# Three row groups for the spreads of B, C and their product, in a two-layer selective scan followed by attention and a feed-forward block

## The edit

`spread_b` and `spread_cg` become one function `spread_bcg`, whose three products stand one after another and read three row groups: B at rows 0 to 15, C at rows 32 to 47, G at rows 64 to 79. For that the buffer `bc` and the matrix `not_first` are made taller and used at rows 64 to 79. B's product now also waits for `bc`. The bank tables and the call lists of all engines are laid out anew; the work in them is otherwise the same.

```diff
 GT = SG * LEN
-B_AT, C_AT, XM = 0, 32, 125
+B_AT, C_AT, G_AT, XM = 0, 32, 64, 125
 STEP_AT = (32, 64, 96)
...
 
 
...
-XP_BANKS = (5, 5, 7, 0, 3, 4, 2, 7)
-S_BANKS = ((7, 4, 2), (1, 0, 5), (3, 2, 6), (1, 6, 2), (6, 2, 4), (6, 3, 5), (0, 5, 4), (3, 5, 2))
-B_BANKS = (7, 0, 7, 0, 4, 7, 2, 0)
...
-B_BANKS = (7, 0, 7, 0, 4, 7, 2, 0)
-G_BANKS = (4, 5, 4, 5, 5, 6, 4, 3)
-C_BANKS = (2, 1, 3, 7, 7, 3, 1, 4)
...
+B_BANKS = (5, 1, 6, 1, 3, 4, 4, 7)
+G_BANKS = (2, 7, 3, 5, 1, 2, 5, 0)
+C_BANKS = (4, 5, 1, 3, 5, 3, 0, 6)
...
-        not_first = sb("not_first", [NS, P])
+        not_first = sb("not_first", [G_AT + NS, P])
...
-        bc = sb("bc", [NS, 2, GT])
+        bc = sb("bc", [G_AT + NS, 2, GT])
...
-            def spread_b(j):
+            def spread_bcg(j):
                 pe.wait_ge(dbl_ready, j + 1)
+                pe.wait_ge(bc_ready, j + 1)
                 nc.tensor.matmul(bank[:, B_BANKS[j], :], picked0[B_AT:B_AT + NS, :], dbl[B_AT:B_AT + NS, j % 2, :],
                                  start=True, stop=True).then_inc(b_ready, 1)
-
-            def spread_cg(j):
-                pe.wait_ge(dbl_ready, j + 1)
-                pe.wait_ge(bc_ready, j + 1)
                 nc.tensor.matmul(bank[:, C_BANKS[j], :], picked0[C_AT:C_AT + NS, :], dbl[C_AT:C_AT + NS, j % 2, :],
                                  start=True, stop=True).then_inc(c_ready, 1)
-                nc.tensor.matmul(bank[:, G_BANKS[j], :], not_first[:, :], bc[:, j % 2, :],
+                nc.tensor.matmul(bank[:, G_BANKS[j], :], not_first[G_AT:G_AT + NS, :], bc[G_AT:G_AT + NS, j % 2, :],
                                  start=True, stop=True).then_inc(g_ready, 1)
 
...
@@ TensorE's list
-            pe.wait_ge(bc_ready, 1)
-            project_x(1)
             pe.wait_ge(bc_ready, 2)
-            pe.wait_ge(conv[0], 9)
             pe.wait_ge(conv[1], 9)
             pe.wait_ge(dbl_ready, 2)
             project_steps(1)
-            pe.wait_ge(delta_ready, 1)
-            spread_b(0)
             pe.wait_ge(delta_ready, 3)
-            spread_cg(0)
+            spread_bcg(0)
             pe.wait_ge(conv[2], 9)
             count_short(0)
-            states_pe(0)
             pe.wait_ge(bx_ready, 3)
+            pe.wait_ge(flag_ready, 1)
             project_in(2, 2)
+            pe.wait_ge(t_ready, 3)
+            turn_in(3, 0)
...
             pe.wait_ge(sz_ready, 21)
-            count_short(5)
+            count_short(6)
             pe.wait_ge(sz_ready, 22)
-            count_short(6)
-            pe.wait_ge(conv[1], 24)
             project_x(7)
-            states_pe(5)
+            states_pe(6)
+            pe.wait_ge(bx_ready, 21)
             pe.wait_ge(conv[2], 24)
-            turn_x(0)
-            pe.wait_ge(bx_ready, 21)
-            pe.wait_ge(flag_ready, 7)
-            pe.wait_ge(p_done, 18)
             project_steps(7)
             pe.wait_ge(x_out, 2)
             project_qk(0, 0)
-            states_pe(6)
             pe.wait_ge(bc_ready, 8)
+            pe.wait_ge(t_ready, 21)
+            project_qk(0, 1)
             pe.wait_ge(k_out, 1)
-            project_qk(0, 1)
-            pe.wait_ge(t_ready, 21)
             project_out(5, 0)
+            pe.wait_ge(p_done, 21)
...
@@ VectorE
-            nc.vector.memset(not_first[0:1, :], 0.0).then_inc(prep, 1)
+            nc.vector.memset(not_first[G_AT:G_AT + 1, :], 0.0).then_inc(prep, 1)
...
-                nc.vector.tensor_tensor(bc[:, j % 2, :], dbl[B_AT:B_AT + NS, j % 2, :],
+                nc.vector.tensor_tensor(bc[G_AT:G_AT + NS, j % 2, :], dbl[B_AT:B_AT + NS, j % 2, :],
```

More of the change, by code:

```diff
@@ L59 @@
[L59 to L68, removed]
@@ new lines @@
+O_BANKS = ((4, 2), (2, 3), (4, 7), (0, 6), (6, 3), (7, 0), (0, 3), (3, 5))
+WSUM_BANK = 0
+TX_BANKS = ((3, 7), (7, 2), (4, 2), (3, 1))
+Q_BANKS = ((3, 2), (1, 5), (7, 3), (7, 0))
+K_BANKS = ((7, 5), (7, 2), (6, 0), (5, 1))
+V_BANKS = ((3, 5), (0, 3), (4, 5), (5, 3))
+SC_BANKS = ((1, 2, 7), (0, 6, 3), (5, 4, 1), (3, 5, 4), (6, 7, 2), (0, 4, 3), (1, 5, 6), (1, 5, 6), (2, 7, 1),
+    (6, 0, 3), (4, 5, 2), (4, 1, 5), (6, 1, 5), (3, 2, 4), (3, 2, 4), (1, 5, 3))
+PV_BANKS = (2, 1, 3, 2, 2, 0, 0, 4, 6, 0, 1, 6, 7, 1, 2, 1)
@@ L743, in _ @@
             scale(6)
+            first_tap(5, 1)
+            first_tap(5, 2)
+            take_xt(6, 0)
+            take_xt(6, 1)
+            states_act(3)
             silus()
@@ L958, in _ @@
+            round_hidden(3)
+            silu_gate(7)
             square_scores(15)
-            round_input(9)
-            round_hidden(4)
             take_attention(12)
             take_attention(13)
-            silu_gate(7)
+            round_input(8)
+            round_input(9)
             take_sums(14)
+            take_sums(15)
+            take_input(8)
+            round_hidden(4)
+            round_hidden(5)
+            take_input(9)
+            round_hidden(6)
+            take_attention(14)
@@ L1552, in _ @@
             project_v(1)
+            pe.wait_ge(q_out, 6)
+            turn_input(0)
+            pe.wait_ge(q_out, 8)
+            turn_input(1)
+            pe.wait_ge(h_att, 3)
+            pe.wait_ge(k_out, 4)
+            scores(4)
             pe.wait_ge(attn_ready, 4)
-            pe.wait_ge(k_out, 3)
-            pe.wait_ge(q_out, 6)
-            scores(4)
-            pe.wait_ge(h_att, 3)
+            pe.wait_ge(v_out, 4)
             scores(5)
+            pe.wait_ge(qxt_ready, 2)
             pe.wait_ge(sq_ready, 13)
-            pe.wait_ge(v_out, 4)
@@ L1591, in _ @@
+            turn_attention(5)
+            pe.wait_ge(sg_ready, 1)
+            project_out(7, 0)
+            pe.wait_ge(sg_ready, 2)
+            project_out(7, 1)
+            pe.wait_ge(att_out, 5)
+            project(4)
+            pe.wait_ge(att_out, 6)
+            project(5)
+            pe.wait_ge(y_done, 2)
+            project_qk(2, 0)
+            pe.wait_ge(h_added, 15)
             pe.wait_ge(nm_out, 7)
-            turn_attention(5)
-            pe.wait_ge(h_added, 15)
-            project_up(1, 1)
+            project_qk(2, 1)
@@ L1630, in _ @@
             pe.wait_ge(sq_ready, 26)
+            turn_sums(6)
+            pe.wait_ge(sq_ready, 27)
+            turn_sums(7)
+            pe.wait_ge(sq_ready, 28)
             values(8)
-            project_up(2, 1)
-            pe.wait_ge(sq_ready, 28)
+            pe.wait_ge(sq_ready, 29)
             values(9)
-            project(6)
+            pe.wait_ge(attn_ready, 7)
+            turn_attention(6)
+            turn_attention(7)
             pe.wait_ge(sq_ready, 32)
@@ L1638, in _ @@
             pe.wait_ge(sq_ready, 33)
-            values(10)
+            project(6)
+            turn_input(2)
+            pe.wait_ge(att_out, 8)
+            project(7)
             pe.wait_ge(nm_out, 9)
@@ new lines, in _ @@
+            pe.wait_ge(h_att, 8)
+            pe.wait_ge(sq_ready, 35)
+            turn_x(3)
+            pe.wait_ge(sq_ready, 36)
+            project_up(2, 1)
+            pe.wait_ge(attn_ready, 9)
+            project_up(2, 0)
+            project_up(3, 1)
+            turn_attention(8)
+            pe.wait_ge(x_out, 7)
+            turn_attention(9)
+            pe.wait_ge(x_out, 8)
+            values(10)
+            project(8)
+            pe.wait_ge(sg_ready, 3)
+            project_up(3, 0)
@@ new lines, in _ @@
+            pe.wait_ge(qxt_ready, 5)
+            project_up(4, 1)
+            project_up(4, 0)
+            pe.wait_ge(y_done, 3)
+            project(9)
+            turn_input(5)
+            pe.wait_ge(h_att, 9)
+            turn_input(6)
+            pe.wait_ge(sg_ready, 4)
+            pe.wait_ge(y_done, 4)
+            project_qk(3, 0)
+            pe.wait_ge(h_att, 10)
+            values(11)
+            pe.wait_ge(sg_ready, 5)
+            project_up(5, 1)
+            pe.wait_ge(nm_out, 11)
@@ L1658, in _ @@
+            project_up(5, 0)
+            pe.wait_ge(y_done, 5)
+            project_up(6, 1)
+            project_up(6, 0)
+            turn_hidden(0)
+            pe.wait_ge(q_out, 14)
+            turn_sums(10)
+            pe.wait_ge(sg_ready, 6)
+            turn_hidden(1)
+            pe.wait_ge(sg_ready, 7)
+            pe.wait_ge(y_done, 6)
+            project_qk(3, 1)
             pe.wait_ge(nm_out, 12)
             turn_sums(11)
-            pe.wait_ge(y_done, 3)
-            project(8)
@@ L1725, in _ @@
-            turn_hidden(2)
-            pe.wait_ge(h_out, 1)
+            pe.wait_ge(yt_ready, 1)
+            turn_input(7)
+            pe.wait_ge(q_out, 16)
+            turn_attention(10)
+            turn_attention(11)
+            pe.wait_ge(yt_ready, 2)
+            project_down(0)
+            pe.wait_ge(k_out, 8)
+            pe.wait_ge(v_out, 7)
+            scores(12)
+            pe.wait_ge(h_out, 1)
+            pe.wait_ge(qxt_ready, 8)
+            pe.wait_ge(v_out, 8)
+            scores(13)
@@ L1727, in _ @@
+            pe.wait_ge(att_out, 11)
+            turn_hidden(2)
```

(214 more changed lines are left out.)

1364 lines of the change are left out of this document (583 added, 781 removed).

## The program it belongs to

```python
def _mamba_block(x, in_proj_w, conv_w, conv_b, x_proj_w, dt_proj_w, dt_proj_b, A_log, D, out_proj_w):
    xz = x @ in_proj_w
    xr, res = jnp.split(xz, 2, axis=-1)
    ...
    xr = jax.nn.silu(jnp.swapaxes(xc + conv_b[:, None], 1, 2))
    A = -jnp.exp(A_log)
    x_dbl = xr @ x_proj_w
    dt, Bm, Cm = jnp.split(x_dbl, [DT_RANK, DT_RANK + D_STATE], axis=-1)
    delta = jax.nn.softplus(dt @ dt_proj_w + dt_proj_b)
    y = _selective_scan(xr, delta, A, Bm, Cm, D)   # h = exp(delta A) h + delta B u;  y = sum over n of h C, + u D
    return y * jax.nn.silu(res) @ out_proj_w
```

## The kernel as it stood

| what | value |
|---|---|
| time, median of 3 | 353.76 us (352.7 to 354.34) |
| profiled execution | 353.34 us, span 351.5 us |
| TensorE (PE) busy | 299.7 us, 85% |
| VectorE (DVE) busy | 289.5 us, 82% |
| ScalarE (ACT) busy | 295.5 us, 84% |
| GpSimd (POOL) busy | 199.5 us, 57% |

### Profiler output for the unedited kernel

One profiled execution on the slowest core, in us unless ns is written; L12 is line 12 of the kernel. 1 busy time (PEld: TensorE's weight loads), 2 busy tenths in 40 slices (PEclk: granted clock), 3 DMA queues, 4 the chain that ended last, 5 costly groups with the idle time before them and its releaser, 6 DMA issues.

```text
span 351.5 us, 6267 instructions
## 1 busy us (share of the span) xinstructions
PE 299.7 (85%) x1714; PEld 166.7 (47%) x1714; DVE 289.5 (82%) x741; ACT 295.5 (84%) x624; POOL 199.5 (57%) x190
## 2 busy tenths in 40 slices
PE   0099997798788997896998899999999999999675
PEld 0033431235234463333662338585785783777343
DVE  3037899998889999999999998998446789679985
ACT  2339999889868899999996698954986999999996
POOL 6753017785877974954958669739100506415770
PEclk9999998599679999997999699999999999999989
DMA  6896000000000000000000000000000000000013
GB/s 158 127 263 122 1 0 2 0 1 2 2 0 1 1 2 0 1 1 2 1 0 1 3 0 1 6 0 2 1 3 2 2 1 3 0 14 24 1 35 114
DMA packets 7135, 7.88 MB, mean 22 GB/s; under 512 B 1643, under 2 KB 6138, under 8 KB 7098
## 3 DMA queue, kind: packets, MB, share of 16 engines
q1 hardware_dynamic: 5464, 5.71, 5.1%
q0 software_dynamic: 768, 1.57, 3.8%
q10 hardware_dynamic: 866, 0.17, 0.2%
HBM read 5.87 MB, written 1.57 MB: 21 GB/s over the span
## 4 chain that ended last, share of the span: by engine, by line
PE 62%; ACT 17%; issue 9%; DVE 7%; POOL 2%; DMA 1%; PEld 0%; DVEq 0%; ACTq 0%; PEldq 0%; POOLq 0%
PE bank L1053 11%; PE bank L1135 6%; PE bank L1059 5%; PE bank L1185 5%; PE bank L1154 4%; PE bank L1234 4%; PE bank L1198 3%; PE bank L1068 3%; PE bank L1220 3%; PE bank L1157 2%; PE bank L1042 2%; PE bank L1206 2%; PE bank L1075 2%; ACT pair L338 1%; ACT dl L346 1%
## 5 line engine op out<-in xcount | busy, mean ns | idle before, releaser
L1053 PE MATMUL bank<-ring,win 128*128 128x512 f32 x96 | 52.7, 676 | 5.2 <-issue 2.5
L2192 DVE SCALAR_TENSOR_TENSOR pair<-bank,cw,pair 128x500 f32<-128x500 f32 (+2 forms) x72 | 50.8, 736 | 4.6 <-ACT pair L338 2.6
L1894 POOL TENSOR_TENSOR arena<-arena 128x512 f32<-128x512 f32 x24 | 35.2, 1475 | 32.7 <-DVE arena L2241 19.1
L1876 POOL TENSOR_TENSOR arena<-arena,dl 128x512 f32<-128x512 f32 x24 | 30.9, 1306 | 14.9 <-DVE dl L2184 14.8
L1135 PE MATMUL bank<-wout,pair 128*128 128x192 f32 x192 | 35.1, 340 | 1.4 <-DVE arena L2216 0.9
L1135 PEld LDWEIGHTS bank<-wout,pair 128*128 128x128 f32 x192 | 32.4, 197 | 6.3 <-issue 3.8
L1888 POOL TENSOR_TENSOR pair<-pair,arena 128x512 f32<-128x512 f32 x24 | 34.2, 1454 | 0.0
L1903 POOL TENSOR_TENSOR most<-ms,half 128x1 f32<-128x1 f32 x16 | 8.7, 553 | 44.8 <-DVE ms L2370 44.7
L1053 PEld LDWEIGHTS bank<-ring,win 128*128 128x128 f32 x96 | 17.8, 206 | 32.7 <-issue 22.2
L1882 POOL TENSOR_TENSOR du<-dl,pair 128x512 f32<-128x512 f32 x24 | 30.9, 1309 | 1.1 <-DVE dmin L2201 1.0
L2222 DVE TENSOR_TENSOR_SCAN arena<-arena 128x512 f32<-128x512 f32 x24 | 30.1, 1261 | 0.6 <-ACT arena L393 0.4
(11 more groups left out here) (176 smaller groups left out, 827.7 us busy)
## 6 DMA issues: line engine op xcount, KB each, us to landing
out<-h SPq DMA_DIRECT2D x16, 96.0 KB, 1.6
win<-in_w SPq DMA_DIRECT2D x2, 384.0 KB
arena<-ffn_in_t SPq DMA_DIRECT2D x1, 768.0 KB, 7.1
wout<-out_w SPq DMA_DIRECT2D x2, 288.0 KB, 3.4
win_rest<-in_w SPq DMA_DIRECT2D x2, 192.0 KB
arena<-ffn_out_t SPq DMA_DIRECT2D x1, 384.0 KB, 9.7
wa<-w_qkv SPq DMA_DIRECT2D x1, 384.0 KB
h<-emb,idx POOLq DMA_INDIRECT x16, 5.3
```

Source lines behind the costliest of these rows:

```text
L1053: nc.tensor.matmul(bank[:, IN_BANKS[j][m], :], win[:, j // NG, m * P:(m + 1) * P], xtr[:, j % 2, i, :], start=True, stop=False)
L1876: nc.gpsimd.tensor_tensor(relu_s[:, c, :], relu_s[:, c, :], dl[:, j % NG, c, :], ALU.subtract).then_inc(rest_done, 1)
L1894: nc.gpsimd.tensor_tensor(yv[:, c, :], yv[:, c, :], bx[:, c, :], ALU.add).then_inc(yv_done, 1)
L2192: nc.vector.scalar_tensor_tensor(acc, seqs(bank[:, IN_BANKS[j][c], :])[:, :, 0:LEN - tap], cw[:, j // NG, c, TAPS - 1 - tap:TAPS - tap], a ...
```

## Expected

It took VectorE as fullest from 50 to 200 us and TensorE as the limit from about 200 us. It summed 353.8 - 2.3 (spreads) - 0.3 (work pulled ahead) to 351.2 us, range 345.5 to 356.5.

## Timing with the edit

Run time went up by 1.8%.

The changed kernel takes 359.8 us (median of 4, 359.7 to 360.21), against 353.23 us before: 1.0179 times, 95% interval 1.0145 to 1.0212. By the ratio it is slower by 6.3 us, outside the range that was given. The profiled execution took 359.71 us, its span is 357.8 us. One execution in this document, of 370.04 us, was slow (over 1.5% above the fastest of its kernel) and is left out of the time and ratio of its kernel, the changed one without the third row group, whose trace is of that execution.

The account below looks back on a forecast made before the run.

Parts of the forecast that it names:

- The saving on TensorE: All eight chunks: the B, C and G spreads in three row groups take about 10.8 us, so TensorE loses 9.9 us.
- Its share in the time: Before 200 us most only lengthens TensorE's idle time; 1.1 us credited there, 1.24 us for the eighth chunk, 2.3 us together.
- the new order: All engines' queues rewritten: perhaps 0.3 us gained from work pulled ahead; each long wait closed or opened, some tenths to 2 us.
- B's later coming: B's spread waits for VectorE's product B times C, which takes back one of two chain spreads, 1.05 and 1.12 us.
- the move of G's rows: G's operands move to other partitions, at no cost.
- The rival named in the prediction: Before 200 us VectorE idles 0.7 us more per chunk, 5.6 us added against 2.3 saved: 357 us; slower given 0.28.

## Looking back

### Why the prediction was wrong

**The saving on TensorE was right.** The prediction took B, C and G in three row groups to need no more time than C and G did. The spreads' busy time fell from 9.9 + 10.8 us to about 11 us. The Trainium skill, page "TensorE: Matmul & The Clock Gate", section "Measured speedup vs the span model", has small products in different row groups running together, with 3.07 times for four; here the three of chunk 6 start within 0.04 us of each other and each takes 0.69 us or less, so the trace agrees that they run together.

**Its share in the time was mis-sized.** The prediction let 2.3 of the 9.9 us count, since VectorE is busy for 28.7 to 29.5 of 30 us in most stretches before 200 us. (It also called all engines nearly full there, but GpSimd worked 20.8 of 30 us in 110:140.) Putting G back into B's row group, with everything else left alone, cost 5.6 us in the changed kernel, and 4.9 us for six chunks in the old order. So a nearly full VectorE did not hide TensorE's work: in the old order the x projection of chunk 7 ended at 210.3 instead of 206.4 us. That a result which comes later from TensorE holds up the next chunk's chain through VectorE, ScalarE and GpSimd is a reading of the lists, and no run parts it.

**What joining and the new order cost was the step that failed.** The prediction charged B's later coming with about 1.1 us, gave the new order a gain of 0.3 us and the move of G's rows nothing. The measured outcome is a sum of two: with the third row group taken out of the changed kernel it was 1.0338 times the kernel before (1.0293 to 1.0384), so the new lists, banks and joined places cost 3.4%, 12 us, and the third row group pays 5.6 us of it back; 6.3 us remain. That is the main cause: where the calls stand and wait, not what the products take. How the 12 us are shared between joining and the new lists and banks isn't shown. With the old lists kept and six of the eight spreads joined, the kernel was just as slow (359.1 us, 1.0195, and 1.0335 without the third row group), so joining costs as much even where little else is moved, and the new lists did not win it back. In the old lists the cost shows as a wait: VectorE waited 6.8 us for B, in three waits of up to 3.8 us, where it had waited 0.3 us. In the new lists that wait is 0.7 us, and the loss has another form, told below. With three spreads joined, those with the two old places at most 1.7 us apart, it was 1.0031 (0.9999 to 1.0063): no loss and no gain. Moving G's rows alone was 1.0035 (1.0013 to 1.0057), some 1 us.

**The rival named in the prediction had the side, not the form.** It had VectorE idle 0.7 us more in each chunk and 357 us. In the changed kernel VectorE is hardly more idle: up to the last convolution of chunk 7 (the last of the eight chunks) it has been idle for 31.7 us against 30.6, but busy for 172.2 us against 165.4. The 6.7 us more are mostly work that stands ahead of that convolution and stood behind it before: four normalisations of the attention input (2.9 us), one multiplication by C (0.7) and one skip (0.6); and instructions that took longer, the check of the decay 1.6 us in all and the scans 0.6. So the last x projection ended at 209.4 instead of 202.7 us. From there TensorE is full (45.0 of 45 us in 235:280), and the delay of 6.7 us is carried to the end, where 6.3 us are left. In every kernel traced, the stretch from there to the end took 148.0 to 150.2 us.

**What stays open** is which place of the lists carries how much. The accounting above is from the two traces. When the normalisations were put behind the convolutions, with the projections ordered as before, the last convolution came 3.4 us and the x projection 2.3 us earlier in the fastest execution, but the median time was 358.55 us, the ratio 1.0178 against 1.0179. When a wait of 4.75 us on TensorE at 159 us was taken away by an earlier product, the kernel became slower (363.26 us). Single repairs did not find the 12 us. Neither the new lists and banks with the spreads kept apart nor the new banks alone were tried, nor joined spreads in a full layout of another kind.

**TensorE's clock is a part, not the cause.** The mean granted clock was 0.928 against 0.947, and the output projection took 40.3 instead of 35.1 us, with 40 instead of 9 of its 192 instructions at the lower of the clock's two levels. But filling TensorE's idle time with products that nothing needs brought the mean clock to 0.951 and one half of an output projection from 4.18 to 2.12 us, and the kernel took 360.33 us all the same: what it gained ended in a wait for VectorE. Only where the lower level fell on an x projection did the filling help: 363.26 to 361.26 us, in the kernel whose product of B and C for chunk 5 stood earlier in VectorE's list.

### What to carry to other kernels

When products are joined to run side by side, ask what each consumer does at the moment when its operand used to come: the joined group comes when the last of its operands is ready, and an engine that works through a fixed list waits at the first one (here, in the old lists, 6.8 us for products of about 1.2 us each). Price a new layout of the lists as a term of its own, with a range at least as wide as the saving; taking the saving back out of the new kernel by one constant shows both terms apart. A wait that is removed on one engine is no gain until the next wait on the same path has been read.

### What the runs showed of the hardware

TensorE's granted clock fell to its lower level after idle time, and a wait that was removed brought a longer such spell further on: with the product of B and C for chunk 5 moved forward and the output projection of chunk 3 done 8.4 us earlier by it, TensorE was idle for 6.0 us in one piece, the spell there was 10.2 us (from 165.2) instead of 6.8 (from 160.8), and the x projection, most of it in that spell, took 4.67 us instead of 2.81. With 64 idle products in the idle stretches it took 2.81 us, and the whole kernel 0.8% less.

Some short VectorE instructions took several times as long beside GpSimd. The whole groups in the changed kernel (busy us, mean ns of one):

```profile
L2286 DVE TENSOR_SCALAR ring<-h,mv,rstd 128x192 f32<-128x192 f32 x16 | 6.8, 459 | 0.0
L2181 DVE CUSTOM_DVE_ANT_0 short<-enough,dmin 128x3 f32<-128x3 f32 x8 | 4.0, 494 | 0.5 <-issue 0.4
```

and the same two before:

```profile
L2313 DVE TENSOR_SCALAR ring<-h,mv,rstd 128x192 f32<-128x192 f32 x16 | 5.2, 371 | 1.5 <-POOL rstd L1899 1.5
L2208 DVE CUSTOM_DVE_ANT_0 short<-enough,dmin 128x3 f32<-128x3 f32 x8 | 2.3, 297 | 0.0
```

The instruction on three columns takes 0.14 to 0.16 us alone and up to 1.32 us; a normalisation 0.37 and up to 1.33; a scan 1.21 and up to 1.95. Nearly all of these long ones lie beside a GpSimd instruction for their whole length or nearly, as in the 2.35 us for three normalisations at 199.23 us (one scan of 1.38 us, in the kernel before, lies beside one for 0.3 us only). More telling is how they end. Six of the sixteen checks on three columns, in the two traces, took 0.20 us or more, and each ended 0.02 us after a GpSimd instruction did. Two of them in the changed kernel, with that instruction:

```profile
176.11 0.75 DVE L2181 CUSTOM_DVE_ANT_0 short<-enough,dmin 128x3 f32<-128x3 f32 x1
175.57 1.27 POOL L1861 TENSOR_TENSOR pair<-pair,arena 128x512 f32<-128x512 f32 x1
227.29 1.30 DVE L2181 CUSTOM_DVE_ANT_0 short<-enough,dmin 128x3 f32<-128x3 f32 x1
227.30 1.27 POOL L1855 TENSOR_TENSOR du<-dl,pair 128x512 f32<-128x512 f32 x1
```

When the second of these began, the GpSimd instruction before the one shown was still running. Others beside GpSimd took no longer than alone. By the Trainium skill, page "SBUF — State Buffer", section "SBUF: two separate sides", the two engines share a pair of ports, and when a VectorE instruction with two inputs in SBUF meets a GpSimd instruction that reads SBUF, the first to start holds the pair for its whole length and the other is blocked. The ends of the long checks agree with that. A check of 0.16 us at 129.94 us, inside a GpSimd instruction on 128x4 that also reads SBUF, does not, and no run here moved GpSimd's work to test it.
